# Token-major end of a four-layer attention and FFN kernel: the turn one step later, the down-projection two steps later, the clip right behind the next product

**Profiler page.** How to read it: one execution, slowest core, us unless ns; L and a number is a source line. 1 busy time by engine, 2 the same in 40 slices (tenths; PEclk the granted TensorE clock), 3 DMA queues, 4 the chain that set the end, 5 groups by cost and what they waited for, 6 DMA issues and landing times. The chain is left out here.

```text
span 2344.1 us, 27737 instructions
## 1 busy us (share of the span) xinstructions
PE 1964.9 (84%) x9748; PEld 1131.0 (48%) x9748; DVE 1117.2 (48%) x2178; ACT 994.8 (42%) x2092; POOL 584.0 (25%) x655
## 2 busy tenths in 40 slices
PE   2888678979926899998999999999799997569865
PEld 0433336734413485485447754577445665234342
DVE  6745226823275494493246622466210321647554
ACT  1662025512125774673836637366221121316643
POOL 4410018300022533242512212022220151431010
PEclk9999888988977999999999999999898998779978
DMA  7610321010020000101000000000215231253000
GB/s 222 192 59 37 90 93 38 6 68 0 0 108 1 1 1 1 54 1 55 0 1 1 1 1 0 1 1 1 92 36 193 95 129 43 101 161 74 22 3 16
DMA packets 46789, 117.19 MB, mean 50 GB/s; under 512 B 8588, under 2 KB 27801, under 8 KB 40726
## 3 DMA queue, kind: packets, MB, share of 16 engines
q1 hardware_dynamic: 43580, 106.54, 13.5%
q0 software_dynamic: 3072, 8.87, 1.2%
HBM read 84.74 MB, written 30.51 MB: 49 GB/s over the span
## 5 line engine op out<-in xcount | busy, mean ns | idle before, releaser
L2445 PEld LDWEIGHTS bank<-qa_cross_probs_t,qa_vx 128*128 128x128 f32 x1024 | 123.9, 191 | 85.0 <-ACT qa_cross_probs_t L2072 85.0
L2064 ACT ACTIVATE qa_cross_probs<-bank,qa_cross_neg_max 128x512 f32<-128x512 f32 x128 | 88.0, 688 | 157.2 <-DVE qa_cross_neg_max L2033 157.0
L2445 PE MATMUL bank<-qa_cross_probs_t,qa_vx 128*128 128x128 f32 x1024 | 145.7, 285 | 4.8 <-ACT qa_cross_probs_t L2072 4.8
L2439 PE MATMUL bank<-qa_kx,qa_qx 128*128 128x512 f32 x256 | 130.5, 594 | 3.2 <-PEq L49 3.2
L2033 DVE TENSOR_REDUCE qa_cross_neg_max<-bank 128x1 f32<-128x512 f32 x128 | 88.6, 692 | 88.5 <-PE bank L2439 88.5
L2217 POOL TENSOR_TENSOR qa_cross_shifted<-qa_cross_low,qa_cross_grid 128x512 f32<-128x512 bf16 x32 | 36.8, 1151 | 278.8 <-DVE qa_cross_grid L2210 278.8
L389 DVE TENSOR_REDUCE ca_neg_max<-bank 128x2 f32<-128x1024 f32 x64 | 77.4, 1221 | 41.5 <-PE bank L313 31.8
L389 DVE TENSOR_REDUCE ia_neg_max<-bank 128x2 f32<-128x1024 f32 x64 | 77.4, 1221 | 31.2 <-PE bank L313 31.0
L1825 ACT ACTIVATE f_hid<-bank,f_b 128x320 f32<-128x320 f32 x64 | 33.7, 527 | 131.2 <-PE bank L1775 131.2
L1786 PE MATMUL bank<-f_w,f_hid 128*128 128x256 f32 (+1 forms) x384 | 88.9, 384 | 0.5 <-ACT f_hid L1825 0.5
L407 ACT ACTIVATE ca_probs_t<-bank 128x512 f32<-128x512 f32 x128 | 72.8, 598 | 34.1 <-PE bank L339 33.2
(11 more groups left out here) (530 smaller groups left out, 4461.6 us busy)
## 6 DMA issues: line engine op xcount, KB each, us to landing
f_w<-in_f_w SPq DMA_DIRECT2D x21, 1024.0 KB, 7.2
ca_k<-k_scratch SPq DMA_DIRECT2D x8, 768.0 KB, 5.6
ia_k<-k_scratch SPq DMA_DIRECT2D x8, 768.0 KB, 5.7
f_w<-in_f_w SPq DMA_DIRECT2D x1, 3840.0 KB, 12.0
k_scratch<-ca_k_parts SPq DMA_DIRECT2D x4, 768.0 KB, 3.7
ca_q<-q_scratch SPq DMA_DIRECT2D x8, 384.0 KB, 6.7
key_windows<-la_rows SPq DMA_DIRECT2D x12, 256.0 KB, 3.7
k_scratch<-ia_k_parts SPq DMA_DIRECT2D x4, 768.0 KB, 3.7
```

Source lines behind the costliest of these rows:

```text
L2064: nc.scalar.activation(probs[:, i % 3, cols], score_bank(i)[:, cols], ACT.Exp, bias=neg_max[:, i % 4, s:s + 1], accum_out=sums[:, i % 4, s ...
L2439: return nc.tensor.matmul(bank[:], qx[:, h, b * S + qt * P:b * S + (qt + 1) * P], kx[:, h // 2, b * SK:(b + 1) * SK], start=True, stop=True)
L2445: last = nc.tensor.matmul(bank[:, kk * P:(kk + 1) * P], vx[:, b * KC + c, h // 2 * HD:(h // 2 + 1) * HD], probs_t[:, c, :], start=(c == 0) ...
```

**Old kernel.**

| | us |
|---|---|
| median of 3 runs | 2342.24 (2337.85 to 2347.18) |
| the profiled execution, its own time | 2345.95 |
| its span in the trace | 2344.1 |
| granted TensorE clock, mean over the span | 0.924 |
| `token_tail`, first DVE instruction to the end of the span | 2225.7 to 2344.1 |
| its loop over tiles | 2257.5 to 2344.1 |

**Computes.**

```python
def _qdq(x):                                   # int8 round trip, per token
    s = jnp.maximum(jnp.max(jnp.abs(x), axis=-1, keepdims=True) / 127.0, 1e-08)
    return jnp.clip(jnp.round(x / s), -127.0, 127.0) * s

def bit_linear(x, w, b):
    gamma_x = jnp.clip(jnp.max(jnp.abs(x), axis=-1, keepdims=True), 1e-05, None)
    scale_x = 127.0 / gamma_x
    x_dq = jnp.clip(jnp.round(x * scale_x), -128.0, 127.0) / scale_x
    gamma_w = jnp.clip(jnp.mean(jnp.abs(w)), 1e-05, None)
    w_dq = jnp.clip(jnp.round(w / gamma_w), -1.0, 1.0) * gamma_w
    return jnp.einsum('bsd,hd->bsh', x_dq, w_dq) + b
gate = jax.nn.silu(bit_linear(x, gate_w, gate_b))      # 256 -> 1024
val = bit_linear(x, val_w, val_b)                      # 256 -> 1024
return bit_linear(gate * val, out_w, out_b)            # 1024 -> 256
...
x = x + _L3_xattn_ref(_layernorm(x, axis=-1), ctx_2048, ...)
x = x + _L3_ffn_ref(_layernorm(x, axis=-1), ...)
```

**Change tried.**

- First part, PE and ACT: turns, copies and joins go half by half (turn 0 and 1, join 0 and 1, then turn 2 and 3, join 2 and 3) and no longer all turns first, then all joins. On ACT the copies of a half stand before the `keep` copies of that half.
- The token turns `turn_x`: four, then `up(0)`, then the other four. ACT copies the first four, takes the first SiLU, and copies the other four ahead of the second SiLU.
- Loop, PE: up(t+1), turn_h(t-1), down(t-2), one round more.
- Loop, DVE: product of tile i, clip of tile i-1, peak and scales of tile i, add of tile i-3; one round more.
- ACT's loop keeps its order SiLU(t), shift(t-1), copy(t-2). No arithmetic and no instruction is added or left out.

```diff
--- before.py
+++ after.py
@@ -2925,20 +2925,23 @@
                                                 weights.out[:, k * D:(k + 1) * D], start=(k == 0), stop=(k == FC - 1))
                     last.then_inc(down_done, 1)
 
-                for j in range(PAIRS):
-                    turn_o(j)
-                for j in range(PAIRS):
-                    join(j)
-                for t in range(NT):
+                for hn in range(NH):
+                    turn_o(2 * hn)
+                    turn_o(2 * hn + 1)
+                    join(2 * hn)
+                    join(2 * hn + 1)
+                for t in range(HT):
                     turn_x(t)
                 up(0)
-                for t in range(NT + 1):
+                for t in range(HT, NT):
+                    turn_x(t)
+                for t in range(NT + 2):
                     if t + 1 < NT:
                         up(t + 1)
-                    if t < NT:
-                        turn_h(t)
-                    if t >= 1:
-                        down(t - 1)
+                    if 1 <= t <= NT:
+                        turn_h(t - 1)
+                    if t >= 2:
+                        down(t - 2)
 
             @block.scalar
             def _(act):
@@ -2956,10 +2959,10 @@
                     if t % HT == 0:
                         act.wait_ge(o_scaled, t // HT + 1)
                     shift(tokens[:, t, :], stat[:, 1, t:t + 1]).then_inc(o_shifted, 1)
-                for j in range(PAIRS):
-                    act.wait_ge(o_turned, j + 1)
-                    nc.scalar.copy(o_t[:, 2 * j:2 * j + 2].rearrange("p t c q -> p (t c q)"), g.bank[j]).then_inc(o_copied, 1)
                 for hn in range(NH):
+                    for j in (2 * hn, 2 * hn + 1):
+                        act.wait_ge(o_turned, j + 1)
+                        nc.scalar.copy(o_t[:, 2 * j:2 * j + 2].rearrange("p t c q -> p (t c q)"), g.bank[j]).then_inc(o_copied, 1)
                     keep(2 * hn)
                     keep(2 * hn + 1)
                     act.wait_ge(x_measured, NT * 2 // NH * (hn + 1))
@@ -2971,10 +2974,16 @@
                     if t % HT == 0:
                         act.wait_ge(x_scaled, t // HT + 1)
                     shift(tokens[:, t, :], x_scale[:, t:t + 1]).then_inc(x_shifted, 1)
-                for t in range(NT):
+                def copy_x(t):
                     act.wait_ge(x_turned, t + 1)
                     nc.scalar.copy(xq_t[:, t, :], g.bank[t % 4][:, 0:(DC + 1) * P]).then_inc(x_copied, 1)
+
+                for t in range(HT):
+                    copy_x(t)
                 for t in range(NT + 2):
+                    if t == 1:
+                        for later in range(HT, NT):
+                            copy_x(later)
                     if t < NT:
                         act.wait_ge(gate_done, t + 1)
                         if t >= 2:
@@ -3032,7 +3041,7 @@
                     dve.wait_ge(x_shifted, HT * (hn + 1))
                     steps.do(v.tensor_scalar(xq[:, rows, 0:D], tokens[:, rows, :], ROUND, 127.0, ALU.subtract, ALU.min))
                     v.tensor_scalar(xq[:, rows, 0:D], xq[:, rows, 0:D], -128.0, None, ALU.max).then_inc(x_rounded, 1)
-                for i in range(NT + 2):
+                for i in range(NT + 3):
                     if i < NT:
                         t = i
                         dve.wait_ge(value_done, t + 1)
@@ -3042,6 +3051,17 @@
                         h = hid[:, t % 3, :]
                         v.tensor_tensor(h.rearrange("p (n h) -> p n h", n=2), g.psum[:, 6:8, :],
                                         silu[:, t % 2, :].rearrange("p (n h) -> p n h", n=2), ALU.mult).then_inc(h_done, 1)
+                    if 1 <= i <= NT:
+                        t = i - 1
+                        dve.wait_ge(h_shifted, t + 1)
+                        if t >= 2:
+                            dve.wait_ge(h_turned, t - 1)
+                        v.tensor_scalar(hq[:, t % 2, :], hid[:, t % 3, :], ROUND, 127.0, ALU.subtract, ALU.min).then_inc(h_rounded, 1)
+                        dve.wait_ge(h_rounded, 2 * t + 1)
+                        v.tensor_scalar(hq[:, t % 2, :], hq[:, t % 2, :], -128.0, None, ALU.max).then_inc(h_rounded, 1)
+                    if i < NT:
+                        t = i
+                        h = hid[:, t % 3, :]
                         dve.wait_ge(h_done, t + 1)
                         steps.do(v.tensor_reduce(peak[:, t:t + 1], h, AX.X, ALU.max, apply_absolute_value=True))
                         steps.do(v.tensor_scalar(peak[:, t:t + 1], peak[:, t:t + 1], v_scale[:, t:t + 1], 1e-5, ALU.mult, ALU.max))
@@ -3050,16 +3070,8 @@
                                         ALU.mult, ALU.mult).then_inc(h_scaled, 1)
                         steps.mark(v.tensor_scalar(out_scale[:, t:t + 1], peak[:, t:t + 1], 1.0 / 127.0, weights.gamma[:, 2:3],
                                                    ALU.mult, ALU.mult))
-                    if 1 <= i <= NT:
-                        t = i - 1
-                        dve.wait_ge(h_shifted, t + 1)
-                        if t >= 2:
-                            dve.wait_ge(h_turned, t - 1)
-                        v.tensor_scalar(hq[:, t % 2, :], hid[:, t % 3, :], ROUND, 127.0, ALU.subtract, ALU.min).then_inc(h_rounded, 1)
-                        dve.wait_ge(h_rounded, 2 * t + 1)
-                        v.tensor_scalar(hq[:, t % 2, :], hq[:, t % 2, :], -128.0, None, ALU.max).then_inc(h_rounded, 1)
-                    if i >= 2:
-                        t = i - 2
+                    if i >= 3:
+                        t = i - 3
                         dve.wait_ge(down_done, t + 1)
                         if t % 2 == 0:
                             dve.wait_ge(x_biased, t // 2 + 1)
```

**Estimate beforehand.** The prediction took a serial ring between PE and DVE, not throughput, to bound the last 87 us. Loop 32, end 1.5 and first part 2 made 35.5 us off 2342: 2307 us, range 2299 to 2319.

**Outcome.** New time over old: 0.9831, so faster.

| | before | after |
|---|---|---|
| median, us | 2342.24 (2337.85 to 2347.18) | 2303.06 (2297.44 to 2307.57) |
| span of the profiled execution | 2344.1 | 2301.6 |
| granted clock over the span | 0.924 | 0.934 |

The ratio is 0.9831, with a 95% interval of 0.9802 to 0.9860: 39 us less, 1.7% faster.

What follows compares the result with a forecast made beforehand.

Steps and rivals of the forecast that it cites:

- main mechanism: Loop: turning one step later cuts the serial PE-DVE ring; six steps fall from 10.2 to about 5.0 us.
- three terms of its sum: Loop 32 us, last product to last add 1.5 us, first part 2 us: 35.5 us off 2342.
- the smallest term: Last product to last add, 12.9 us before: 1.5 us off, fewer instructions queueing before its clip, extra loop round empty.
- PE's halved clock: Loop: granted clock 0.78 in this stretch, its halves put down to PE's pauses.
- DVE's 4.7 us of busy time a tile: Loop after the cut: DVE, the busiest engine, plus 0.3 us of gaps sets about 5.0 us a step.
- the loop's term: Six steps from 10.2 to about 5.0 us, less 0.5 in two without residual add: 32 us less.
- an overlooked wait: Loop: a missed wait closes the ring again, steps stay at 10.2 us, deeper pipeline adds one: about 2352 us.
- a clock that stays at half: Loop: PE would set 7.9 us a step, giving about 2324 us.

**Why the prediction was right.**

The forecast was 2307 us, 2299 to 2319, faster; measured were 2303.06. Its main mechanism was right; all three terms of its sum were off in size, and one of the two reasons that it gave for the smallest term bought nothing.

**The main cause.** The gain comes from the loop over the eight token tiles, and there from one thing: on PE the turn of tile t, with the down-projection behind it, moved one step later. Before, PE could not start the projections of tile t+2 until it had turned tile t, and the clip of tile t stood on DVE behind the product, peak and scales of tile t+1; each engine waited for the other in every step, a closed ring of waits. The last six steps took 10.3 us each on average, and after the change 4.5. The first-to-last-product stretch fell from 64.9 to 30.3 us, 34.6 of the 38.9 us that this stage lost. With the clip alone put back behind the scales, and the later turn kept, the kernel took 2304.2 us (ratio to before 0.982, against 0.983 for the whole change) and that stretch 30.4 us. So the later turn is enough, and the clip's new place adds nothing that the time shows. With the clip's new place kept and the first part of the stage put back to the old order, the stretch took 30.3 us in one run, so the first part has no share in it. No run has the later turn as its only change.

**The clip's place works, but only where the turn is not moved.** With the clip ahead of the peak and PE's old order, the kernel took 2322.6 us, 22 less than before: peak and scales leave the ring, and a step takes 6.5 us at full clock. The two moves attack the same ring, so their gains do not add: 22 us for the clip's place alone, about 40 for the later turn (measured together with the new first part), 39 for all. The prediction gave the clip no price of its own.

**The clock is a part of it, as said.** The prediction put PE's halved clock down to its pauses. With nothing changed but 14 extra matmuls in each of six pauses, the granted clock of a step was 1.00, the step took 8.5 in place of 10.2 us, and the kernel 2331.1 us, 13 less. So of the 34.6 us of the loop 9.0 came back by clock alone; the other 25.6 are what is left for the cut of the ring. Had all six steps taken the 8.5 us of the last five, the clock's share would be an estimated 10.4. Of TensorE the Trainium skill says (TensorE: Matmul & The Clock Gate, "What's actually happening") that its clock has two states, 1.2 GHz when cold and 2.4 GHz when warm, set by how busy it has lately been; the trace agrees, since in the kernel with only the clip moved the same eight down-projection matmuls took 1.91 us in a step with a granted clock of 0.79 and 1.04 us in the next one at 1.00.

**What sets a step now.** The prediction took DVE's 4.7 us of busy time a tile and 0.3 us of gaps, 5.0. The step is 4.5 us: DVE is busy 4.38 us of 4.52. So 0.3 us are missing from the busy time and 0.2 from the gaps. The busy time per tile was read rightly for the order of before (the two steps ahead of the last product had 4.66 and 4.67 us), but in the new order more DVE instructions stand next to each other that do not wait for each other, and such neighbours overlap. Here the peak starts 0.09 us before the clip ahead of it has ended:

```profile
2284.34 0.43 DVE L3061 TENSOR_SCALAR tt_hq<-tt_hq 128x1024 bf16<-128x1024 bf16 x1
2284.68 1.21 DVE L3066 TENSOR_REDUCE tt_peak<-tt_hid 128x1 f32<-128x1024 f32 x1
```

That made the loop's term 34.6 us where the forecast had 32. PE was overestimated too, without effect: the forecast gave it 4.7 us a step at full clock, while turn, down-projection and projections together took 4.1 at a granted clock of 1.00, in the kernel with the pauses filled.

**The end of the loop.** The forecast took 1.5 us off the stretch from the last product to the last add; in the two traces it fell by 3.0, from 12.9 to 9.9. Before, DVE had an add in front of the last clip, and this add waited for a down-projection (start, us, then in brackets the idle time and what ended it):

```profile
2330.49 0.43 DVE L3060 TENSOR_SCALAR tt_hq<-tt_hq 128x1024 bf16<-128x1024 bf16 x1
2332.93 0.48 DVE L3068 SCALAR_TENSOR_TENSOR tt_kept<-bank,tt_out_scale,tt_kept 128x256 f32<-128x256 f32 x1 [2.01 <-PE bank L2924]
2333.33 0.68 DVE L3058 TENSOR_SCALAR tt_hq<-tt_hid 128x1024 bf16<-128x1024 f32 x1
```

The values for that last clip were there at 2331.01, when ACT's shift ended; the clip began at 2333.33. After the change the last clip began 0.04 us behind its shift. The prediction saw fewer instructions in front of it, but not this wait, and it left the clock out of this term. The clock is the larger part. In the kernel with the pauses filled, whose order is that of before, the stretch took 10.8 us at a granted clock of 1.00, against 12.9 at 0.73: 2.0 us. The kernel with only the clip moved, also at 1.00, had the 9.9 of the whole change: 0.9 us for DVE's order. Each is from one trace, and the clock at the end of the loop differs between traces: this stretch read 9.9 us at 0.83 and 11.6 at 0.60 in two kernels with the same code for it.

**The first part.** The forecast took 2 us off; the two traces show 1.3 (36.0 to 34.7 us up to the first product). Taken whole, this is not clear of the spread: kernels that have the old first part read 36.0, 36.0, 34.3 and 36.7 us there, and those with the new one 34.7 and 33.9. Its two reasons can be told apart. The first projections no longer wait for all eight token turns, and this paid. The chain up to them, before and then after:

```profile
2255.85 0.44 DVE tt_xq L3034
...
2256.33 1.46 PE bank L2890 x12
2257.79 3.87 PE bank L2904 x12
```

```profile
2251.45 1.44 PE bank L2890 x12
2252.89 3.82 PE bank L2904 x12
```

Before, the chain goes through the second half's rounding and turns; after, from the first half's turns straight to the projections. From the first token turn to the first product it took 7.1 us before and 5.3 after; the other kernels with the old order had 7.1, 6.6 and 7.4, the other one with the new order 5.0. The other reason, that the first norm starts earlier, was true and bought nothing: from the stage's start the norm came at 11.7 us in place of 13.3, but the first token turn at 29.4 in place of 28.9. DVE rounds the first half only behind the norm of the second half, which now came later: PE waited 2.05 us for ACT's copy before the second half's joins.

**The ways that were named for the other side** did not come. One was an overlooked wait, such as the turn's on the previous copy out of its banks, that would close the ring again (about 2352 us): DVE had no idle time ahead of any product but the first. The other was a clock that stays at half, with PE at 7.9 us a step (about 2324 us): the granted clock between the first and the last product was 1.00. The 7.9 us do not fit the forecast's own scaling; 6.0 us at 0.78, which it took for 4.7 at full clock, would be 9.4 at half.

**What to carry to other kernels.**

Where two engines each show long idle time ended by the other, follow one item round the loop and count which instructions stand between a result and its use only because of the written order; issuing the consumer one step later on the engine that is blocked takes the whole detour out. Here that needed no more buffers, and the end of the loop did not grow (12.9 to 9.9 us) although it has one round more. Reordering the producer's engine shortens the same ring but does not break it, so price the two moves together, not as a sum. Once the ring is cut, a step costs the busiest engine, and if TensorE is in the ring, part of the gain is its clock: reading durations at both granted clocks gives a first size of that part (8 us were expected of the filled pauses in this way, 13 measured).

**What the runs showed of the hardware that was not expected.**

- The same wait of TensorE was followed by either clock. In the kernel with the clip ahead of the peak alone, two turns in a row each came after a wait of 2.38 us; the first ran its eight matmuls in 1.03 us and the second in 0.62, and the two steps took 8.05 us at 0.79 and 6.46 us at 1.00. So the steps of one loop had two lengths with identical instructions.
- DVE instructions that did not wait for each other started up to 0.09 us before the one ahead had ended (peak behind clip, product behind add). The sum of single durations overstates a dense DVE step: 4.8 us by the rows, 4.5 measured. The Trainium skill (VectorE: DVE Perf Modes, "The DRAIN you can't avoid") says that the next operation does not start until the pipe is empty, and adds that one that is not held starts earlier; this trace shows the latter.
- The stage was entered between 2221.4 and 2231.0 us in the traces of six kernels whose code ahead of it is the same. Spans of whole executions could not have told parts of 1 to 3 us apart. Distances within the stage spread too, by some 2 us for the same code (34.3 to 36.7 us up to the first product), and part of that is the clock: the first group of joins took 1.03 us in the kernel that read 34.3 and 1.84 to 1.91 in the others with the old order. Distances between two events close together told more.
